# A graph network's second layer: message rows fetched by GpSimd a turn ahead, and source lanes loaded tile by tile in layers 1 and 3

### What does this kernel compute?

```python
edge_index = jnp.stack([src, dst])
# layer 1
aggregated = jax.ops.segment_sum(x[src], dst, num_segments=num_nodes)
# layer 2: the message depends on the source row and on one of three edge types
msg_input = jnp.concatenate([x[src], x[dst]], axis=-1)
all_msgs = jnp.einsum('ec,tch->eth', msg_input, Wmsg) + bmsg
messages = jnp.take_along_axis(all_msgs, edge_type[:, None, None], axis=1)[:, 0]
agg = jax.ops.segment_sum(messages, dst, num_segments=N)
# layer 3
msg = x[row] * norm[:, None]
out = jax.ops.segment_sum(msg, col, num_segments=N) + b
```

### What does the change do?

Layer 2: there are now two places for fetched rows, the old one in `ring_raw` and one over the two lists `lanes` and `lanes_t`, which are no longer needed by then. The four fetches of turn 0 are issued before the loop; in turn i, the fetched rows of the same turn are scattered after tile 0, and the fetches of turn i + 1 are issued behind tiles 1 and 2. Before, the fetches of turn i were issued behind tiles 3 and 4 of turn i, and their rows were scattered after tile 0 of turn i + 1. The number of transfers is the same.

Layers 1 and 3: the lanes of three tiles came in one transfer of 384 KB, which waited until all three tiles' one-hots were built; now each tile's lanes come in a transfer of its own, and VectorE waits before each tile. Layer 2 keeps the transfers of up to three tiles.

```diff
 def fills_before(stage, r):
-    return sum(RR for s in FILLS[:FILLS.index(stage)] if s[0] == "g" or r % LANE_SETS == 0)
+    return sum(RR for s in FILLS[:FILLS.index(stage)] if s != ("s", 2) or r % LANE_SETS == 0)
...
-        fetched_rows = ring_raw[:, RING * BLK * ROW_G:(RING + 1) * BLK * ROW_G].rearrange("p (k w) -> p k w", k=BLK)
...
-        lanes = sb("lanes", [P, TILES * BLK], BF16)
-        lanes_t = sb("lanes_t", [P, TILES * BLK], BF16)
+        lane_lists = sb("lane_lists", [P, 2, TILES * BLK], BF16)
+        lanes, lanes_t = lane_lists[:, 0, :], lane_lists[:, 1, :]
+
+        fetched_rows = [v.rearrange("p (k w) -> p k w", k=BLK) for v in (
+            ring_raw[:, RING * BLK * ROW_G:(RING + 1) * BLK * ROW_G],
+            lane_lists[:, :, :].rearrange("p v n -> p (v n)").bitcast(F32)[:, 0:BLK * ROW_G])]
...
             def load_lanes(layer, i):
                 wide = SPAN[layer]
-                for r in range(0, RING, LANE_SETS):
-                    n = min(LANE_SETS, wide - r)
+                step = LANE_SETS if layer == 2 else 1
+                for r in range(0, wide, step):
+                    n = min(step, wide - r)
                     if layer > 1 or not first_of(i):
                         sp.wait_ge(src_hots, i * wide + (GATHERED[layer] - wide + r + n))
                     sp.sem_inc(issued, 1)
-                    sp.dma_start(lane_bc[r // LANE_SETS][:, 0:n, :].rearrange("p r n -> p (r n)"),
+                    sp.dma_start(lane_bc[r // LANE_SETS][:, r % LANE_SETS:r % LANE_SETS + n, :].rearrange("p r n -> p (r n)"),
...
                 def fetch_messages(i, k):
                     pool.indirect_dma_start(
-                        fetched_rows[:, k, 0:D], None, msg_rows,
+                        fetched_rows[i % 2][:, k, 0:D], None, msg_rows,
...
-                        fetched_rows[:, :, :].rearrange("p k w -> p (k w)"), None,
+                        fetched_rows[i % 2].rearrange("p k w -> p (k w)"), None,
...
                 if layer == 2:
                     pool.wait_ge(msgs_out, 16 * STEPS)
                     pool.sem_inc(issued, 1)
+                    for k in range(BLK):
+                        fetch_messages(0, k)
 
                     for i in range(RR):
                         for r in range(WIDE):
                             scatter_block(i, r)
-                            if r == 0 and i > 0:
-                                scatter_fetched(i - 1)
-                            if r == WIDE - 2 and i > 0:
+                            if r == 0:
+                                scatter_fetched(i)
+                            if r == 1 and 0 < i < RR - 1:
                                 pool.wait_ge(fetched_sent, 16 * i)
                                 pool.sem_inc(issued, 1)
-                            if r >= WIDE - 2:
+                            if r in (1, 2) and i < RR - 1:
                                 for k in range(2):
-                                    fetch_messages(i, 2 * (r - WIDE + 2) + k)
-                    scatter_fetched(RR - 1)
+                                    fetch_messages(i + 1, 2 * (r - 1) + k)
...
                 def one_hots(i):
                     for r in range(RING):
-                        if r % LANE_SETS == 0:
-                            dve.wait_ge(rows_in[r], i * 16 + (16 * fills_before(("s", layer), r) + 16))
-                            dve.sem_inc(issued, 1)
+                        dve.wait_ge(rows_in[r], i * 16 + (16 * fills_before(("s", layer), r) + 16))
```

### What does the profiler show before the change?

One profiled execution on the slowest core, in us unless ns is written; L12 is line 12 of the kernel. 1 busy time (PEld: TensorE's weight loads), 2 busy tenths in 40 slices (PEclk: granted clock), 3 DMA queues, 4 the chain that ended last, 5 costly groups with the idle time before them and its releaser, 6 DMA issues.

```text
span 4051.7 us, 87622 instructions
## 1 busy us (share of the span) xinstructions
PE 2958.0 (73%) x22101; PEld 2576.2 (64%) x22102; DVE 2473.0 (61%) x6634; ACT 1086.2 (27%) x3283; POOL 1929.5 (48%) x1876
## 2 busy tenths in 40 slices
PE   8455544444368886786888799999879976777996
PEld 7222322222257755776887499999868866776884
DVE  6666666666657785333777644444447774334887
ACT  0111000000011144554222332222223037788003
POOL 3777777777710034775000067777754005774000
PEclk9999999999999998998999899999989988998998
DMA  6444444444467725776776344444457826786883
GB/s 190 145 142 141 149 142 142 143 147 142 130 193 232 231 71 183 267 273 201 237 235 187 106 155 157 159 158 161 135 168 222 251 71 218 263 273 207 266 264 116
DMA packets 431355, 736.72 MB, mean 182 GB/s; under 512 B 71749, under 2 KB 207566, under 8 KB 430270
## 3 DMA queue, kind: packets, MB, share of 16 engines
q1 hardware_dynamic: 336846, 498.35, 41.0%
q0 software_dynamic: 94448, 237.72, 16.2%
HBM read 486.89 MB, written 294.76 MB: 193 GB/s over the span
## 4 chain that ended last, share of the span: by engine, by line
POOL 28%; PE 20%; issue 19%; DMA 16%; DVE 8%; DVEq 3%; SPq 2%; ACT 2%; POOLq 1%; ACTq 0%
POOL slots L639 18%; PE ps L1205 12%; DMA gbuf<-ring_raw,to_blk 8%; POOL gbuf L687 6%; POOL ring_raw L692 3%; DMA ring_raw<-msg_rows,tables 2%; DMA ring_raw<-gbuf 2%; DMA ring_raw<-slots 2%; DVE hot_raw L1631 2%; DVEq L424 2%; PE ps L1084 2%; DVE hot_raw L1623 1%; SPq L424 1%; PE ps L1279 1%; PE ps L1242 1%
## 5 line engine op out<-in xcount | busy, mean ns | idle before, releaser
L1205 PE MATMUL ps<-ring_raw,hot_raw 128*128 128x128 f32 (+2 forms) x8256 | 1028.2, 281 | 195.0 <-DVE hot_raw L1623 132.7
L1205 PEld LDWEIGHTS ps<-ring_raw,hot_raw 128*128 128x128 f32 x8256 | 969.0, 193 | 265.5 <-DVE hot_raw L1623 94.4
L687 POOL DMA_INDIRECT gbuf<-ring_raw,to_blk x731 | 755.6, 1034 | 790.4 <-ACT ring_raw L841 431.2
L639 POOL DMA_INDIRECT slots<-ring_raw,idx_edges x782 | 764.8, 978 | 240.9 <-issue 240.9
L1231 PE MATMUL ps<-big,hot_raw 128*128 x5160 | 585.2, 276 | 25.1 <-ACT ring_raw L841 20.0
L1231 PEld LDWEIGHTS ps<-big,hot_raw 128*128 128x128 f32 x5160 | 579.0, 192 | 31.7 <-issue 31.3
L1119 PE MATMUL ps<-big 128*49 128x343 bf16 (+6 forms) x784 | 263.4, 489 | 406.1 <-DVE big L1519 404.8
L1119 PEld LDWEIGHTS ps<-big 128*49 128x49 bf16 x784 | 113.9, 159 | 548.8 <-DVE big L1519 314.6
L1641 DVE TENSOR_TENSOR big<-big,ps 128x128 f32 (+2 forms) x1032 | 295.0, 286 | 272.6 <-PE ps L1205 229.9
L841 ACT COPY ring_raw<-ps 128x512 f32<-128x512 f32 x473 | 278.1, 589 | 655.2 <-DMA gbuf<-ring_raw,to_blk 425.3
L1623 DVE SCALAR_TENSOR_TENSOR hot_raw<-ring_raw,back,lane_ids 128x512 f32<-128x512 f32 x516 | 385.5, 747 | 90.3 <-DMA ring_raw<-slots 46.2
(11 more groups left out here) (260 smaller groups left out, 3409.9 us busy)
## 6 DMA issues: line engine op xcount, KB each, us to landing
ring_raw<-gbuf SPq DMA_DIRECT2D x774, 268.0 KB, 3.3
ring_raw<-slots SPq DMA_DIRECT2D x258, 272.0 KB, 3.5
ring_raw<-in_edge_attr SPq DMA_DIRECT2D x111, 448.0 KB, 4.0
zr<-lane_rows SPq DMA_DIRECT2D x129, 384.0 KB
zt<-lane_rows SPq DMA_DIRECT2D x86, 384.0 KB
pays_raw<-key_rows SPq DMA_DIRECT2D x112, 224.0 KB
big<-src_rows SPq DMA_DIRECT2D x112, 112.0 KB
slots<-ring_raw,idx_edges POOLq DMA_INDIRECT x782
```

Of the source, the lines that this page charges most:

```text
L639: pool.indirect_dma_start(edges, bass.IndirectOffsetOnAxis(idx_edges[0:n, u, j:j + 1], 0), edge_rows[0:n, u, j, :], None).then_inc(scatter ...
L687: pool.indirect_dma_start(gbuf, bass.IndirectOffsetOnAxis(to_blk[:, t:t + 1], 0), node_rows[:, r, :], None, bounds_check=NBLK - 1, oob_is_ ...
L1205: ins = pe.matmul(bank(r % 3, width), hots[:, r, j * P:(j + 1) * P], rows[:, j, 0:width], start=j == 0, stop=j == BLK - 1)
```

### How fast was the old version?

| | before |
|---|---|
| median of 3 runs | 4054.66 us |
| profiled execution, its time / its span | 4053.73 us / 4051.7 us |
| busy: TensorE, VectorE, ScalarE, GpSimd | 73%, 61%, 27%, 48% of the span |
| GpSimd in the stretch 3500 to 3650 us (layer 3) | 113 indirect scatters |
| DMA in that stretch | 0.80 busy; hardware queue 5436 packets, 14.85 MB, 36.4% of 16 engines; software queue (GpSimd's) 8830 packets, 25.65 MB, 43.6% |

### What did the forecast say?

GpSimd was taken to set layer 2's pace, with TensorE's floor about as long. From 4054.7 us, 43 us came off for layer 2 and zero for the lanes of layers 1 and 3: 4012 us, range 3996 to 4033.

### What happened to the run time?

The edit saved 1.2% of the run time.

Six executions after the change had a median of 4000.66 us (3995.93 to 4007.68), six of before 4053.16 us: ratio 0.9876, 95% interval 0.986 to 0.9892, so about 50 us faster (44 to 57). The profiled execution took 3993.36 us, span 3991.5 us, granted clock 0.965 (before 4053.73 us, 4051.7 us, 0.961).

What follows compares the result with a forecast made beforehand.

Steps and rivals of the forecast that it cites:

- issued a turn ahead: Layer 2's gather: a fetch issued that early has landed long before its rows are sent on, so the waits go.
- the 53 us: Layer 2's gather: GpSimd's 634 us less 581 us of transfers; waits, nearly all of which the change takes away.
- a floor of 583 us: Layer 2's gather: TensorE's own shortest time, at 13.5 us a turn from its start near 2322 us.
- one of 581: Layer 2's gather: GpSimd's new time, 430 transfers at 1.35 us each.
- 43 us rather than 53: Layer 2's gather: gain taken as 43 us, since GpSimd and TensorE, so close, hold each other up now and then.
- 2915 to 2925 us: End of layer 2's gather: when the blocks can be loaded back, instead of at 2963.8 us.
- zero for the lanes: Gathers of layers 1 and 3: some 3 us a layer won, about as much lost; counted as zero.
- a like loss to a fuller DMA system: Gathers of layers 1 and 3: about 3 us a layer lost to a DMA system already 0.80 busy.
- VectorE's waits for lanes hardly reach the end: Gathers of layers 1 and 3: GpSimd is almost at its own pace, 1.33 us a scatter, so these waits matter little.
- strongest rival: Layers 1 and 3: smaller lane packets fill DMA engines, scatters land late, each loses 32 us: 4076 us; slower given 0.05.

### Why was the prediction right?

**The main cause.** In layer 2, GpSimd's program set the length of the gather, and each turn it stood still in front of the scatter of fetched rows, because only one other scatter stood between it and the last of the four fetches it needed. Those waits were 44.6 us in 43 turns. The change puts two more scatters between them, the waits go, and the gather falls from 641.4 to 595.5 us, with engines busy as long as before. That is 45.9 of the 60.2 us between the two profiled executions, where the kernels differ by about 50 us. With the layer 2 part alone the kernel took 0.9877 of the time of before, with the whole change 0.9876. The fetches are not a whole turn further ahead, as "issued a turn ahead" suggests: before and after, they stand in the turn before their scatter, and what grew is the distance, from one scatter to three.

**Who sets the pace.** The prediction said that it was GpSimd, though TensorE was busy in 585 of the 608 us of its part of the gather, and found the 53 us by subtracting 430 transfers at 1.35 us from GpSimd's 634 us. That step held: the idle time beyond the usual 0.30 us gaps was 49 us and fell to 4. It is also why the sum by GpSimd's path was the right one and a sum by TensorE's idle time would have been too small: TensorE's part shrank by only 18.8 us, and 27.1 us lay behind its last matmul, where GpSimd worked off its arrears.

**The new floor.** The prediction gave TensorE a floor of 583 us and GpSimd one of 581, and so took 43 us rather than 53, since two engines so close hold each other up. TensorE now takes 589.1 us, and GpSimd 588 us from its first fetch to its last scatter, 1.37 us a transfer where the prediction had 1.35. ScalarE, which before waited 406.0 us in all for scatters to leave, now waits 447.8 us for TensorE. GpSimd waits for others only 4 us in all, TensorE is busy in 583.0 of its 589.1 us, and the reduce's first load came at 595.5 us of the stage, where the prediction's 2915 to 2925 us are 593 to 603. The gain was 45.9 us where 43 were forecast.

**Distance or place.** The change does two things in layer 2, and the prediction did not ask which one counts. With one place and the fetches one tile sooner, the kernel was 26 us faster and TensorE's part of the gather was as short as after the change (586.4 us, against 589.1 after and 607.9 before); with two places and the fetches as late as before, it was 8 us faster, TensorE's part was 609.0 us, and 41 us of waits on messages were back. The distance is what shortened TensorE's part. The drain, from TensorE's last matmul of the gather to the reduce's first load, became short only with both: it was 33.5 us before, 24.6 with two places and late fetches (where the last turn fetches nothing, but GpSimd is still behind), 23.7 with one place and sooner fetches (where GpSimd is less behind, but the last turn still fetches and its scatter stood 5.28 us), and 6.4 us after the change. That one place with all the distance of the change would make GpSimd wait for the old rows to have left is argued, not shown: it was not run, and how the place, the third scatter of distance and the last turn's fetches share the last 15 us stays open. "DMA: Bandwidth & Descriptors" in the Trainium skill says in its section "Anatomy of one DMA — SWDGE (gpsimd) path" that "any semaphore wait happens on the issuing sequencer before dispatch"; the trace agrees, as the idle time stands in GpSimd's own program, ahead of the scatter, and holds all scatters behind it.

**Lanes.** The prediction counted zero for the lanes, as a gain of 3 us a layer against a like loss to a fuller DMA system. This was the term that was mis-sized: alone, the lane part made the kernel 5.3 us faster (2 to 9 us), and the loss did not show, for the DMA share of the two stages stayed at 0.75 and 0.74 with three times the packets. On top of the layer 2 part the timing shows no further gain (0.9877 without, 0.9876 with), which the width of the intervals, 0.3%, allows. That VectorE's waits for lanes hardly reach the end held: about 75 us of them went in layer 1, for 5.2 us of the stage, and 3.5 of these stand in the busy time of GpSimd's scatters (262.78 to 259.28 us), which no run explains. The prediction's strongest rival, 4076 us through fuller DMA engines, was thus not near. "DMA: Bandwidth & Descriptors" in the Trainium skill gives the rule, in its section "Bandwidth", to batch DMAs to 1 MiB or more for 75% of the peak rate or better; its figures are for loads to 128 partitions issued from GpSimd. Read over to the lane loads, which go through the hardware queue, it says that cutting 384 KB into 128 KB should cost. Here it hardly did, and the measurement decides: the hardware queue went from 34.2% to 35.1% of the engines' time in layer 1, and neither of the two gathers became longer.

**What remains.** The prediction for the whole was 4012 us; 4000.66 us came. Of the 11 us, 3 are layer 2, about 5 the lanes, and the rest is within the scatter of the profiles: the part before layer 1, the same code in all six profiled kernels, took between 1543.6 and 1551.2 us. The absolute time is the weaker test: the kernel before itself had a median of 4053.16 us in one batch and 4045.43 us in the other, and with the later one the measured ratio gives an estimated 3995 us, just under the range instead of 5 us above its lower end. So that the time lay inside is partly luck; the terms are the firmer test. As a ratio the forecast was 0.9895, against 0.9876 measured (0.986 to 0.9892).

### What carries over to other kernels?

When an in-order queue holds both transfers and the waits for them, count what stands between a transfer and its use, and move the issue ahead until the wait is gone. That can be a matter of order alone: here it gave half of the gain with one buffer, and a second buffer without more distance a sixth. Sum the path by the engine that is behind at the stage's end, busy time plus usual gaps against its whole stretch: the idle time of the busiest engine misses the arrears that are worked off after it (27.1 of 45.9 us here). A long wait of an engine that is off the path, like VectorE's 75 us for lanes, may be worth a fifteenth of itself (5 us in layer 1).

### What did the runs show of the hardware?

Cutting a broadcast load of 3 KB rows into three of 1 KB rows (12,096 to 36,288 packets for 33 MB) raised its share of the DMA engines only from 34.2% to 35.1%, and the scatters beside it kept 40.0% against 40.3%. GpSimd's scatters even became slightly shorter in that stage, 1005 ns against 1019 ns on average.

An indirect DMA held GpSimd about as long whatever it moved: in layer 2 a fetch of 64 KB was busy 1.04 us and the scatter of a whole tile 1.07 us, each with 0.30 us to the next. In layer 1 such scatters moved 215 KB each (55.59 MB in 258), in 1.00 to 1.02 us.
